# Source scores of a graph attention layer: a product per tile, or two transposes at the end

**Profile.** The page is one execution under the profiler, slowest core; times in us unless marked ns, Lnnn a source line. Parts: engine busy times, 40 slices in busy tenths (PEclk is TensorE's granted clock), DMA queues, the critical chain, the costliest instruction groups (busy, mean ns, idle before and its releaser), DMA issues. The chain is left out here.

```text
span 1780.8 us, 36183 instructions
## 1 busy us (share of the span) xinstructions
PE 1210.7 (68%) x9647; PEld 703.3 (39%) x9648; DVE 1079.9 (61%) x2712; ACT 433.4 (24%) x813; POOL 746.8 (42%) x707
## 2 busy tenths in 40 slices
PE   2999999999995312999950006666566655298873
PEld 1444444444442101555520005555455555243331
DVE  8676676676666224655533108888898888435533
ACT  3534444444443100222211100000111111144320
POOL 3655626556000002433322007777777777102221
PEclk9999999999997555999985555565656555599996
DMA  9655465455330223544334008777788888202221
GB/s 340 210 174 183 120 187 169 119 189 169 122 134 24 72 19 121 190 164 165 130 114 133 0 22 243 229 247 227 245 262 266 253 268 265 84 24 85 80 95 71
DMA packets 144063, 276.44 MB, mean 155 GB/s; under 512 B 33602, under 2 KB 47207, under 8 KB 144020
## 3 DMA queue, kind: packets, MB, share of 16 engines
q1 hardware_dynamic: 103244, 152.38, 26.0%
q0 software_dynamic: 30896, 106.64, 19.8%
q10 hardware_dynamic: 9880, 16.92, 3.1%
HBM read 230.29 MB, written 45.60 MB: 155 GB/s over the span
## 5 line engine op out<-in xcount | busy, mean ns | idle before, releaser
L383 PE MATMUL sums_ps_agg<-xs,sums_adj 128*128 128x512 f16 x1024 | 386.9, 378 | 39.8 <-DVE xs L458 33.7
L1696 PE MATMUL att_ps_out<-att_rows,att_weights 128*64 128x65 f32 x4608 | 280.0, 303 | 180.6 <-DVE att_weights L1665 95.9
L384 PE MATMUL sums_ps_agg<-xs,sums_adj 128*128 128x512 f16 x1024 | 387.1, 378 | 0.0
L1603 POOL DMA_INDIRECT att_rows<-row_d,att_idx x288 | 323.0, 1122 | 113.0 <-issue 68.3
L1696 PEld LDWEIGHTS att_ps_out<-att_rows,att_weights 128*64 128x64 f32 x4608 | 245.9, 210 | 215.3 <-DVE att_weights L1665 141.5
L1656 DVE TENSOR_TENSOR att_higher<-att_t_bc,att_rows 128x512 f32<-128x512 f32 x288 | 198.3, 688 | 0.0
L1665 DVE TENSOR_TENSOR att_weights<-att_higher,att_edges 128x512 f32<-128x512 f32 x288 | 194.5, 686 | 0.0
L386 PE MATMUL sums_ps_deg<-sums_one,sums_adj 128*128 128x1 f16 x1024 | 169.3, 165 | 0.0
L383 PEld LDWEIGHTS sums_ps_agg<-xs,sums_adj 128*128 128x128 f16 x1024 | 98.5, 96 | 165.4 <-issue 35.6
L298 ACT ACTIVATE sums_begun<-sums_slot_row,sums_leads 32x128 f16<-32x128 f32 x320 | 100.4, 388 | 210.8 <-PE sums_ps_row L365 165.5
L386 PEld LDWEIGHTS sums_ps_deg<-sums_one,sums_adj 128*128 128x128 f16 x1024 | 97.9, 96 | 122.7 <-issue 1.1
(11 more groups left out here) (323 smaller groups left out, 1506.4 us busy)
## 6 DMA issues: line engine op xcount, KB each, us to landing
sums_adj_in<-in_adj_t_dram SPq DMA_DIRECT2D x64, 1024.0 KB
att_t_bc<-trow_d ACTq DMA_DIRECT2D x64, 256.0 KB
row_d<-row_all SPq DMA_DIRECT2D x8, 1056.0 KB, 9.0
xs<-in_x_dram SPq DMA_DIRECT2D x8, 1024.0 KB, 12.6
rel_d<-sums_zeros SPq DMA_DIRECT2D x8, 1024.0 KB
agg_d<-sums_agg SPq DMA_DIRECT2D x8, 1024.0 KB
node_parts<-agg_d SPq DMA_DIRECT2D x32, 256.0 KB
node_parts<-in_x_dram SPq DMA_DIRECT2D x32, 256.0 KB
```

Of the source, the lines that this page charges most:

```text
L383: nc.tensor.matmul(ps_agg[:, i, :], block_t, xs[:, j, 0:F], start=(j == 0), stop=False)
L384: nc.tensor.matmul(ps_agg[:, i, :], block_t, xs[:, j, F:2 * F], start=False, stop=(j == NT - 1))
L1603: gp.indirect_dma_start(rows[:, i, :], None, k.row_d, bass.IndirectOffsetOnAxis(ap=idx[half][:, i - begin:i - begin + 1], axis=0), bounds_ ...
L1696: last = nc.tensor.matmul(ps_out[at:at + DH, (DH + 1) * p:(DH + 1) * (p + 1)], weights[:, i, h, :], rows[:, i, (DH + 1) * h:(DH + 1) * (h ...
```

**Timings so far.**

| what | before |
|---|---|
| time, median of 3 runs | 1782.9 us (1782.12 to 1783.83) |
| profiled execution's own time | 1782.56 us |
| its span | 1780.8 us |
| mean granted TensorE clock | 0.795 of full speed |
| TensorE (PE) busy | 1210.7 us, 68% |
| VectorE (DVE) busy | 1079.9 us, 61% |
| GpSimd (POOL) busy | 746.8 us, 42% |
| ScalarE (ACT) busy | 433.4 us, 24% |

**Task.**

```python
Wh = jnp.einsum('nf,hfd->hnd', x, W)
e_src = jnp.einsum('hnd,hd->hn', Wh, a1)
e_dst = jnp.einsum('hnd,hd->hn', Wh, a2)
e = jax.nn.leaky_relu(e_src[:, :, None] + e_dst[:, None, :], ALPHA)
e = jnp.where(adj[None] > 0, e, NEG)
att = jax.nn.softmax(e, axis=-1)
h = jnp.einsum('hnm,hmd->hnd', att, Wh)
h = jax.nn.elu(h)
```

**Change tried.** The 8-column source scores of a tile were computed twice: once beside the destination scores (16 columns, nodes on partitions), and once with nodes along the free axis (8 partitions, `ps_srow`). The second product, its PSUM buffers and its copy are gone. The scores stay in `sd_all`, now with source and destination apart, and at the start of `attention_factors` two transposes of 128 x 128 put (tile, head) on partitions and nodes along the free axis. The maximum is brought to those 128 partitions by one more small copy ahead of its product. The sum with the maximum and the exponential run on 128 partitions x 256 instead of 8 x 4096. The table in DRAM is stored by two transfers instead of one, its groups of 64 nodes in another order, and `load_t` in `attend` works out the row.

```diff
@@ build
-                  nc.sbuf_tensor("s_row", [H, N], f32) as s_row,
-            with (nc.sbuf_tensor("sd_all", [P, NT, 2 * H], f32) as sd_all,
+            with (nc.sbuf_tensor("sd_all", [P, 2, NT, H], f32) as sd_all,
@@ project_nodes
                     nc.tensor.matmul(ps_wh[b][:, :], xt, k.w[:, f, :], start=(f == 0), stop=(f == KF - 1))
-                    nc.tensor.matmul(ps_sd[b][:, 0:2 * H], xt, k.wa[:, f, :], start=(f == 0), stop=(f == KF - 1))
-                    last = nc.tensor.matmul(ps_srow[b][0:H, 0:P], k.wa[:, f, 0:H], xt, start=(f == 0),
+                    last = nc.tensor.matmul(ps_sd[b][:, 0:2 * H], xt, k.wa[:, f, :], start=(f == 0),
                                             stop=(f == KF - 1))
...
-                nc.scalar.copy(sd_all[:, bass.ds(t, 1), :].rearrange("p o h -> p (o h)"), ps_sd[b][:, 0:2 * H])
-                nc.scalar.copy(s_row[:, bass.ds(t * P, P)], ps_srow[b][0:H, 0:P]).then_inc(copied, 1)
+                nc.scalar.copy(sd_all[:, :, bass.ds(t, 1), :].rearrange("p two o h -> p two (o h)"),
+                               ps_sd[b][:, 0:2 * H].rearrange("p (two h) -> p two h", h=H)).then_inc(copied, 1)
@@ attention_factors
-        t_row = sb("t_row", [H, N])
+        t_row = sb("t_row", [P, 2 * P])
...
             dve.wait_ge(max_ready, 1)
+            nc.vector.tensor_copy(d_all[:, :].rearrange("o (t h) -> o t h", h=H),
+                                  d_max[0:1, :].unsqueeze(1).broadcast_to([1, P // H, H])).then_inc(d_ready, 1)
...
-            step.then(nc.vector.tensor_copy(d_col[:, :], ps_small[0:H, 0:1]))
-            nc.vector.tensor_scalar(t_row[:, :], s_row[:, :], d_col[:, 0:1], 0.0, ALU.add,
+            step.then(nc.vector.tensor_copy(d_col[:, :], ps_small[:, 0:1]))
+            dve.wait_ge(s_turned, 1)
+            nc.vector.tensor_scalar(t_row[:, :], ps_s[:, 0:2 * P], d_col[:, 0:1], 0.0, ALU.add,
                                     ALU.max).then_inc(z_ready, 1)
...
         def _(pe):
+            for b in range(2):
+                last = nc.tensor.transpose(ps_s[:, P * b:P * (b + 1)],
+                                           sd_all[:, 0, P // H * b:P // H * (b + 1), :].rearrange("p t h -> p (t h)"),
+                                           k.ident[:, :])
+            last.then_inc(s_turned, 1)
...
-            act.dma_start(k.trow_d.rearrange("s h i -> h s i"),
-                          t_row[:, :].rearrange("h (s i) -> h s i", i=DS)).then_inc(t_st, 16)
-            act.wait_ge(t_st, 16)
+            for b in range(2):
+                act.dma_start(k.trow_d.rearrange("(two b t) h i -> b (t h) two i", two=P // DS, b=2)[b],
+                              t_row[:, P * b:P * (b + 1)].rearrange("p (two i) -> p two i", i=DS)).then_inc(t_st, 16)
+            act.wait_ge(t_st, 32)
@@ attend
         def load_t(eng, s, slot):
+            row = s % (P // DS) * NT + s // (P // DS)
+            if not isinstance(s, int):
+                row = eng.snap(row, min_val=0, max_val=NS - 1)
             eng.dma_start(t_bc[:, bass.ds(slot, 1), :, :].rearrange("p o h i -> p (o h) i"),
-                          k.trow_d[bass.ds(s, 1), :, :].broadcast_to([P, H, DS])).then_inc(t_ld, 16)
+                          k.trow_d[bass.ds(row, 1), :, :].broadcast_to([P, H, DS])).then_inc(t_ld, 16)
```

More of the change, by code:

```diff
@@ L124, in make_kept @@
     k.x1_d = dram("x1_d", [N, F])
-    k.trow_d = dram("trow_d", [NS, H, DS])
+    k.trow_d = dram("trow_d", [P // DS * NT, H, DS])
     k.empty_d = dram("empty_d", [N, 1])
@@ L1236, in make_lists, with project_nodes @@
     return ls
-def project_nodes(nc, k, ins, c_all, cx_all, row_all, sd_all, s_row, x_sum):
+def project_nodes(nc, k, ins, c_all, cx_all, row_all, sd_all, x_sum):
     with ExitStack() as ctx:
@@ L1252, in project_nodes @@
         ps_sd = [ps(f"ps_sd{b}", [P, F]) for b in range(2)]
-        ps_srow = [ps(f"ps_srow{b}", [P, F]) for b in range(2)]
         part_ld = [sem(f"part_ld{b}") for b in range(2)]
@@ L1396, in _, with attention_factors @@
             keep_projected(NT - 1, 1)
-def attention_factors(nc, k, ls, row_all, sd_all, s_row, x_sum):
+def attention_factors(nc, k, ls, row_all, sd_all, x_sum):
     with ExitStack() as ctx:
         sb, ps, sem = stage(nc, ctx, "fact")
-        d_own, d_max, d_col = sb("d_own", [P, H]), sb("d_max", [P, H]), sb("d_col", [H, 1])
+        d_own, d_max, d_col = sb("d_own", [P, H]), sb("d_max", [P, H]), sb("d_col", [P, 1])
+        d_all = sb("d_all", [1, P])
         d_off = sb("d_off", [P, NT, H])
         v_fac = sb("v_fac", [P, NT, H])
-        t_row = sb("t_row", [H, N])
+        t_row = sb("t_row", [P, 2 * P])
         shift, shift_v = sb("shift", [P, 1]), sb("shift_v", [P, 1])
@@ L1415, in attention_factors @@
         ps_small = ps("ps_small", [P, F])
+        ps_s, s_turned, d_ready = ps("ps_s", [P, F]), sem("s_turned"), sem("d_ready")
         ps_x = ps("ps_x", [P, F])
@@ L1431, in _ @@
             nc.vector.memset(shift[:, :], SHIFT).then_inc(shift_ready, 1)
-            nc.vector.tensor_reduce(d_own[:, :], sd_all[:, :, H:2 * H].rearrange("p t h -> p h t"), AX,
+            nc.vector.tensor_reduce(d_own[:, :], sd_all[:, 1, :, :].rearrange("p t h -> p h t"), AX,
                                     ALU.max).then_inc(own_ready, 1)
@@ L1436, in _ @@
             dve.wait_ge(max_ready, 1)
-            nc.vector.tensor_tensor(d_off[:, :, :], sd_all[:, :, H:2 * H],
+            nc.vector.tensor_copy(d_all[:, :].rearrange("o (t h) -> o t h", h=H),
+                                  d_max[0:1, :].unsqueeze(1).broadcast_to([1, P // H, H])).then_inc(d_ready, 1)
+            nc.vector.tensor_tensor(d_off[:, :, :], sd_all[:, 1, :, :],
                                     d_max[:, :].unsqueeze(1).broadcast_to([P, NT, H]),
@@ L1503, in _ @@
             last.then_inc(sum_ready, 1)
-            pe.wait_ge(max_ready, 1)
-            nc.tensor.matmul(ps_small[0:H, 0:1], d_max[0:1, :], k.ones[0:1, 0:1], start=True,
+            pe.wait_ge(d_ready, 1)
+            nc.tensor.matmul(ps_small[:, 0:1], d_all[:, :], k.ones[0:1, 0:1], start=True,
                              stop=True).then_inc(col_ready, 1)
@@ L1517, in _ @@
             nc.scalar.activation(t_row[:, :], t_row[:, :], ACT.Exp, scale=-0.8,
-                                 bias=shift[0:H, 0:1]).then_inc(t_ready, 1)
+                                 bias=shift[:, 0:1]).then_inc(t_ready, 1)
             act.wait_ge(t_ready, 1)
-            act.dma_start(k.trow_d.rearrange("s h i -> h s i"),
-                          t_row[:, :].rearrange("h (s i) -> h s i", i=DS)).then_inc(t_st, 16)
-            act.wait_ge(t_st, 16)
+            for b in range(2):
+                act.dma_start(k.trow_d.rearrange("(two b t) h i -> b (t h) two i", two=P // DS, b=2)[b],
+                              t_row[:, P * b:P * (b + 1)].rearrange("p (two i) -> p two i", i=DS)).then_inc(t_st, 16)
+            act.wait_ge(t_st, 32)
 def tiles_in_order(eng, k, gate, tiles):
@@ L2011, in build @@
             ls.slot_row = sb("lists_slot_row", [NT, P * QT])
-            with (nc.sbuf_tensor("sd_all", [P, NT, 2 * H], f32) as sd_all,
-                  nc.sbuf_tensor("s_row", [H, N], f32) as s_row,
+            with (nc.sbuf_tensor("sd_all", [P, 2, NT, H], f32) as sd_all,
                   nc.sbuf_tensor("x_sum", [P, F], f32) as x_sum):
-                project_nodes(nc, k, ins, c_all, cx_all, row_all, sd_all, s_row, x_sum)
-                attention_factors(nc, k, ls, row_all, sd_all, s_row, x_sum)
+                project_nodes(nc, k, ins, c_all, cx_all, row_all, sd_all, x_sum)
+                attention_factors(nc, k, ls, row_all, sd_all, x_sum)
             further_lists(nc, k, ls)
```

**Outcome.** The edit saved 2.8% of the run time.

The changed kernel took 1730.38 us (median of 4 runs, 1728.13 to 1733.34), against 1782.51 us for the kernel before (4 runs, 1780.2 to 1783.83). The ratio is 0.9717, with a 95% interval of 0.9690 to 0.9744: 52.1 us less, faster than the range of the prediction allowed.

The account below looks back on a forecast made before the run. The prediction took TensorE to bound the kernel in the stage of node products. It summed 1782.9 - 33 (node products) - 1.5 (factors) to about 1748 us, range 1739 to 1762, with a 0.94 chance of faster.

Parts of the forecast that it names:

- The larger term: Stage of node products: removing 128 source-score products takes 32 tiles from 204 us to 171 us, 33 us less.
- the time of a tile after the change: Node products: the slower of TensorE and VectorE's chain sets the tile, about 5.35 us against 6.38 us before.
- the chain of VectorE and GpSimd: Node products: start of normalization to end of GpSimd's reciprocal root, 5.06 us, some 5.3 us with the signal back.
- TensorE's part: Node products: without the source-score product, TensorE needs 5.1 to 5.4 us for a tile.
- the price of the product: Node products: a source-score product takes 0.32 us of TensorE's time, up to 41 us over 128; 0.25 to 0.32 counted.
- a weight load that would then stand open: Node products: the removed product hides a weight load; exposing it loses some of the 0.32 us, leaving 0.25 to 0.32.
- The smaller term: Factors: the shorter source-term pass saves about 1.9 us, transposes and a small copy return some 0.4; net 1.5 us.
- an earlier start of the scaling of rows: Factors: VectorE's 2.34 us pass ahead of the scaling shrinks, 256 elements instead of 4096 a partition; net 1.5 us.
- the table's bytes stay the same: Factors, store of the source-score table: bytes unchanged, and no gain or cost counted for it.
- The strongest way to a slower kernel: Node products: waits on VectorE lower TensorE's clock, 32 tiles take 333 us, kernel about 1910 us; chance of slower 0.03.

**Why the prediction was wrong.**

The direction and the mechanism were right: the source-score product stood on TensorE, which set the time of a tile, and its removal is the main cause of the result. With nothing but the product and its copy left out, the kernel before took 1738.13 instead of 1781.64 us, and its stage of node products 175.6 instead of 218.2 us, just as long as in the fully changed kernel (175.8). With the product put back into the changed kernel the stage took 217.8 us again, and the kernel 1777.58.

The size was wrong: 34.5 us forecast, 52.1 measured. Between the two profiled executions the difference is 49.2 us, 42.4 in the node products and 6.5 in the factors; the other 3 us are the distance of these executions from the medians.

The larger term is the stage of node products: 33 us forecast, 42.4 measured. The step that failed is the time of a tile after the change. The prediction put TensorE at 5.1 to 5.4 us for a tile and the chain of VectorE and GpSimd at 5.3, took 5.35 as the slower of the two, and set 32 such tiles against 204 us. Each part of that was off.

TensorE's part was furthest off, by the price of the product. The prediction read it as the distance from its start to the start of the next product, 0.32 us, and took some off because it thought that the product hid a weight load that would then stand open. It is 0.42 us: a step of a tile takes 1.50 us with it and 1.08 without. No time was lost to a load standing open; on the contrary, the product had also cost something ahead of its own start. The small product before it is followed after 0.22 us by the removed product, but after 0.14 us by the next large one, where that follows directly. And the price is not mainly a matter of columns: with 1 moving column instead of 128 the same product still cost 0.22 us a step. So TensorE's tile is 4.72 us, and VectorE's chain became the limit by a clear margin. Yet this error alone hardly moves the sum: with 0.42 us in it, the 5.3 us of VectorE's chain would still set the tile, and the forecast would be 34 us instead of 33.

What cost the sum is the chain that does set the tile. It runs at 5.17 us and not at 5.3: its tiles take 5.05 and 5.29 us in turn, and the prediction's sum for one tile, with some 0.24 us for the signal back, is the longer of the two. In the trace the normalization starts 0.22 us after the reciprocal root has ended in one tile and 0.03 in the next. Against the 5.35 us that the prediction used, 5.17 is 5.6 us less over 31 periods. The other 4 us are its arithmetic: it put 32 new periods in the place of 204 us and left all that lies around these as it was, while the first normalization to the last has 31 periods (160.2 us), with 4.1 us ahead and 11.5 behind. That VectorE's chain takes part of the gain away, as the prediction said, is shown: TensorE was offered 128 x 0.42 = 53.8 us, the stage gave 42.4, and with one 0.75 us operation taken out of VectorE's chain it gave 14.0 more.

The smaller term is the factors: 1.5 us forecast, 6.5 measured. The part that was forecast, an earlier start of the scaling of rows because the pass over the source terms is shorter, is 1.75 us. The step that failed was "the table's bytes stay the same", taken to mean that the store of the table of source scores costs the same. With the scaled rows themselves stored as before, the stage ends 4.8 us sooner after the scaling begins, 32.5 us instead of 37.3. In the two executions with the old store of the table that stretch took 37.3 and 37.2 us, in the five with the new one 32.5 to 33.9. Starting the new store as late as the old one, beside the row stores, left it at 33.0 us. So the form of the store, one out of 8 partitions or two out of 128, is the cause as far as the runs tell, and not its start. A packet of the old one took 39 ns of an engine and one of the new 16 ns. And with the old one a rest of the row stores comes late: nine of their packets took 2.1 to 4.8 us each instead of 0.09, with 8 to 10 packets under way at a time where there had been some 16, and about 0.4 MB followed until some 35 us after the scaling began. With the new one the rows are through after 25.6 to 27.1 us.

How the old store does that is argued, not shown. The Trainium skill, in "DMA: Bandwidth & Descriptors", under "Why a DMA increments its semaphore by 16 and not by 1", says that a transfer uses the largest number of engines up to 16 that divides the slowest dimension of both its sides. By that the old store, with 8 heads in front, would run on 8 engines and the new ones, with 128 partitions, on 16, and the 8 would come late to their share of the row stores. The packets agree with it: 4096 x 8 terms in runs of 64 are 512 packets, and the records hold 8 more with the old store and twice 16 more with the new ones; and it is about half of the 16 packets at a time that is left under way at the end. No trace here tells which engine a packet ran on, and why nine packets took microseconds stays unexplained.

The strongest way to a slower kernel that the prediction named, a lower clock because TensorE would wait, did not come: TensorE is busy for 90% of the stage, and the granted clock of the stage is 0.96 before and after.

**What to carry to other kernels.**

Price a small product by the period of its loop with and without it, not by the gap behind its row: here half of its 0.42 us stayed with a single column, so few columns do not make a product cheap. Before counting a saving on the limiting engine, work out the chain of the next engine with the same care, since the slower of the two sets the tile: take its pace over several tiles in which nothing else holds it up, as in the first eight periods of the kernel before (5.17 us), not from one tile. And a small transfer in an awkward form, few partitions and many short runs, seems able to hold up the end of a large one that runs beside it (4.8 us here): read the transfers at the end of a stage, not only their bytes.

**What the runs showed of the hardware.**

A float32 product of 128 x 8 weights with 1 moving column still took 0.22 us of TensorE's time in a stream at a granted clock near full. Its two weight loads show a median of 88 ns each in the kernel before, against 190 ns for 128 columns of weights. The Trainium skill, in "TensorE: Matmul & The Clock Gate", under "LDWEIGHTS (loading the stationary operand)", gives a time in proportion to the columns of weights; by that, 8 columns would take an estimated sixteenth of what 128 do. The trace differs: it shows nearly a half, in float32.

VectorE's second mixing operation takes 0.75 us in the first tile and a median of 1.55 us over all. In the second tile it starts at 702.39 us, while GpSimd's sum of the columns runs until 703.38, and ends at 703.93. It looks as if it waited there for GpSimd; that 0.8 us is part of the 5.17 us that now set the tile. No run isolated it, but the one with a mixing operation taken out agrees: the mixing operation that is left took 1.57 us where it started at 707.15 us, within GpSimd's sum (706.91 to 708.17), and 0.75 us where it started at 711.45, just ahead of that sum (711.52). In the first two periods of that run, with no such meeting, the chain took 3.38 and 3.62 us, 1.67 less than the 5.05 and 5.29 with both operations, so more went than the 0.88 us of one operation and its wait.
